# Attention's first step for batch 0 placed in the last steps of token mixing

### What does this kernel compute?

```python
# token mixing, per batch: q, k, v are projections of x (256 tokens x 256 columns)
ew, ek = exp(w_bias * local_mask), exp(k)
y = sigmoid(q) * (ew @ (ek * v)) / (ew @ ek)
h = layernorm(y @ out_w + out_b + x) * ln_g + ln_b
h = concatenate([h, txt], axis=1)
# attention on the normalised rows, causal
q, k, v = heads(norm(h) @ Wq + bq), heads(norm(h) @ Wk + bk), heads(norm(h) @ Wv + bv)
h = h + softmax(causal(q @ k.T / 4)) @ v @ Wo + bo
# feed-forward: two butterflies folded into the weights
h = h + gelu(norm(h) @ W_up + b_up) @ W_dn + b_dn
```

### Which lines change?

The turning, projecting and splitting of batch 0, and the statistics and normalisation of batch 1, move from attention into mixing's steps 17 to 19 (`BATCH + 2` is step 18). In mixing's step 18 VectorE does the residual of batch 14 and the remainder of batch 0 ahead of the quotient of batch 15. The transposed text goes to PSUM banks 3 and 4 instead of 1 and 2. The buffers are laid out in another order, so that batch 0's stack lies over mixing buffers that are free earlier; it waits for `xn_txt_ps` alone. The text values and the bias row move from attention's step 1 to step 2. The ones come from a row that three DMAs spread into the stacks, issued ahead of batch 1's stacking. The core of the diff:

```diff
 # mix_tokens: buffers
+    xn_txt = sb("xn_txt", [P, 4, D])
     x_raw = sb("x_raw", [P, 2, 2, L])
     x_hi = sb("x_hi", [P, 2, 2, L], F32R)
     x_lo = sb("x_lo", [P, 2, 2, L], F32R)
+    ek = sb("ek", [P, 2, 2, D])
+    ekv = sb("ekv", [P, 2, 2, D])
+    k.w_out = [sb(f"w_out_{x}", [P, 2, D], F32R) for x in ("hi", "lo")]
...
 # mix_tokens: scalar
             if turn.is_step(BATCH + 2):
+                k.attend_first["normalise"](act)
                 act.wait_ge(k.xn_txt_ps, 1)
-                act.activation(k.xt_txt[0][:], k.psum[:, KVB:KVB + 2], ACT.Copy).then_inc(k.xt_txt_hi, 1)
-            if turn.is_step(BATCH + 3):
-                k.attend_first["normalise"](act)
-            if turn.is_step(BATCH + 4):
-                k.attend_first["round_xt"](act)
+                act.activation(k.xt_txt[0][:], k.psum[:, TXTB:TXTB + 2], ACT.Copy).then_inc(k.xt_txt_hi, 1)
...
+            if turn.is_step(BATCH + 2):
+                k.attend_first["round_xt"](act)
+                for x in range(2):
+                    k.attend_first["leave_high"](act, x)
             if b := turn.batch(3):
                 act.wait_ge(k.y_ready, b.n + 1)
...
+            if turn.is_step(BATCH + 3):
+                k.attend_second["normalise"](act)
 # mix_tokens: vector (quotient and residual are the old code as functions)
-            if turn.is_step(BATCH + 4):
+            if turn.is_step(BATCH + 2):
+                dve.wait_ge(k.xt_txt_hi, 1)
+                dve.tensor_tensor(k.xt_txt[1][:], k.psum[:, TXTB:TXTB + 2], k.xt_txt[0][:].bitcast(F32),
+                                  ALU.subtract).then_inc(k.xt_txt_lo, 1)
+                k.attend_second["stats"](dve)
+                residual(turn.batch(4))
                 k.attend_first["rest_xt"](dve)
+                quotient(turn.batch(3))
+                return
+            if turn.is_step(BATCH + 3):
+                k.attend_first["split"](dve)
             if b := turn.batch(3):
+                quotient(b)
             if b := turn.batch(4):
+                residual(b)
 # mix_tokens: tensor
-                pe.wait_ge(k.ekv_ready, BATCH)
+                pe.wait_ge(k.y_ready, BATCH - 1)
...
+            if turn.is_step(BATCH + 2):
+                pe.wait_ge(k.ekv_ready, BATCH)
+                pe.wait_ge(k.eq_ready, BATCH)
+                k.attend_first["turn_xn"](pe)
+                for x in range(2):
+                    k.attend_first["project_qk"](pe, x)
 # mix_tokens: gpsimd
+            if turn.is_step(BATCH + 2):
+                pool.wait_ge(k.xt_txt_lo, 1)
+                k.attend_first["put_txt"](pool)
+                k.attend_second["put_txt"](pool)
+                k.attend_second["moments"](pool)
...
+            if turn.is_step(BATCH + 2):
+                moments1(turn.batch(4))
             if b := turn.batch(3):
                 pool.wait_ge(s["y_hi_ready"], b.n + 1)
...
 # attend: buffers
-    q_st = [sb(f"q_st{i}", [SR + NPARTS, NH, S], BF16) for i in range(STACKS)]
-    k_st = [sb(f"k_st{i}", [SR + NPARTS, NH, S], BF16) for i in range(STACKS)]
     rest = sb("rest", [P, 2, 2, S])
     parts = sb("parts", [P, NPARTS, 2, 2 * S], BF16)
+    stacks = [[sb(f"{x}_st{i}", [SR + NPARTS, NH, S], BF16) for x in "qk"] for i in range(STACKS)]
+    q_st, k_st = zip(*stacks)
...
 # attend: sync
+            sp.dma_start(stack[SR:SR + NPARTS], ones_row[:].unsqueeze(1).broadcast_to([NPARTS, NH, S])).then_inc(s["ones_in"], 16)
...
+                if b.n == 1:
+                    guard_mix(sp)
+                    sp.wait_ge(s["ones_set"], 1)
+                    for i in range(STACKS):
+                        spread_ones(k_st[i])
 # attend: split, called in mixing's step 19
+    def split(dve, b):
+        leave_rest(dve, b, 0)
+        split_middle(dve, b, 0)
+        leave_rest(dve, b, 1)
+        split_low(dve, b, 0)
+        split_middle(dve, b, 1)
+        split_low(dve, b, 1)
 # attend: vector (scalar, too, moves its text copy from step 1 to step 2, behind guard_mix)
-            if turn.is_step(1):
+            if turn.is_step(2):
                 dve.wait_ge(s["b_ps"], 1)
 # attend: tensor
-            if own_b:
-                turn_xn(own_b)
+            if own_b and not starts(own_b):
+                turn_xn(pe, own_b)
+            if turn.is_step(2):
+                pe.wait_ge(k.y_ready, BATCH)
+                pe.wait_ge(k.h1_ready, BATCH)
+                project_all_txt()
...
+            if own_b and not starts(own_b):
+                project_qk(pe, own_b, 0)
+                project_qk(pe, own_b, 1)
 # attend: gpsimd
-            if turn.is_step(1):
-                set_ones()
```

More of the change, by code:

```diff
@@ L161, in build @@
             k.ew = sb("ew", [P, 2, L], F32, mixing)
-            k.w_out = [sb(f"w_out_{x}", [P, 2, D], F32R, mixing) for x in ("hi", "lo")]
             mixing_phase = mix_tokens(nc, k, mixing)
@@ L488, in mix_tokens @@
     x_lo = sb("x_lo", [P, 2, 2, L], F32R)
+    ek = sb("ek", [P, 2, 2, D])
+    ekv = sb("ekv", [P, 2, 2, D])
+    k.w_out = [sb(f"w_out_{x}", [P, 2, D], F32R) for x in ("hi", "lo")]
     xt_raw = sb("xt_raw", [P, 2, 2, D])
     xtb = sb("xtb", [P, 2, D])
-    ek = sb("ek", [P, 2, 2, D])
-    ekv = sb("ekv", [P, 2, 2, D])
     eq = sb("eq", [P, 512])
@@ L505, in mix_tokens @@
     zg = sb("zg", [P, 2, D])
-    xn_txt = sb("xn_txt", [P, 4, D])
     x_loaded = [sem(f"x_loaded{i}") for i in range(2)]
@@ L518, in mix_tokens @@
     NUMB, DENB = (3, 6), (4, 7)
+    TXTB = 3
     bank = lambda i: k.psum[:, i]
@@ L593, in step, with quotient @@
                 act.activation(y_hi[:], y[:], ACT.Copy).then_inc(s["y_hi_ready"], 1)
+            if turn.is_step(BATCH + 3):
+                k.attend_second["normalise"](act)
         run_steps(step, BATCH, 5)
     def vector(dve):
+        def quotient(b):
+            dve.wait_ge(k.eq_ready, b.n + 1)
+            dve.wait_ge(s["nd_ps"], b.n + 1)
+            wait_since(dve, s["rec_ready"], b.n)
+            dve.scalar_tensor_tensor(out=den[:], in0=eq[:], scalar=1.0, in1=bank(DENB[b.parity]),
+                                     op0=ALU.add, op1=ALU.mult).then_inc(s["den_ready"], 1)
+            dve.wait_ge(s["den_ready"], b.n + 1)
+            wait_since(dve, k.y_ready, b.n)
+            dve.reciprocal(rec[:], den[:]).then_inc(s["rec_ready"], 1)
+            dve.wait_ge(s["rec_ready"], b.n + 1)
+            wait_since(dve, s["y_lo_ready"], b.n)
+            dve.tensor_tensor(y[:].rearrange("p a l -> p (a l)"), bank(NUMB[b.parity]), rec[:],
+                              ALU.mult).then_inc(k.y_ready, 1)
@@ new lines, in residual @@
+        def residual(b):
+            dve.wait_ge(s["out_ps"], b.n + 1)
+            dve.wait_ge(s["xtb_ready"], b.n + 1)
+            wait_since(dve, s["z_ready"], b.n)
+            dve.tensor_tensor(h1[:].rearrange("p t d -> p (t d)"), bank(OUTB),
+                              xtb[:].rearrange("p t d -> p (t d)"), ALU.add).then_inc(k.h1_ready, 1)
+            dve.wait_ge(k.h1_ready, b.n + 1)
+            wait_since(dve, s["mv1_ready"], b.n * 2)
+            for t in range(2):
+                dve.bn_stats(st1[:, t], h1[:, t]).then_inc(s["st1_ready"], 1)
+            dve.wait_ge(s["st1_ready"], b.n * 2 + 2)
+            wait_since(dve, s["rn1_ready"], b.n)
+            for t in range(2):
+                dve.bn_aggr(mv1[:, t], st1[:, t]).then_inc(s["mv1_ready"], 1)
@@ L605, in step @@
                 k.attend_first["rest_xt"](dve)
+                quotient(turn.batch(3))
+                return
+            if turn.is_step(BATCH + 3):
+                k.attend_first["split"](dve)
             if b := turn.batch(3):
[L608 to L619, removed]
-            if b := turn.batch(4):
[L621 to L633, removed]
@@ L688, in step, with moments1 @@
                 pe.wait_ge(k.xn_txt_ready, 1)
-                pe.wait_ge(k.ekv_ready, BATCH)
+                pe.wait_ge(k.y_ready, BATCH - 1)
                 for c in range(2):
                     for i in range(4):
-                        last = pe.transpose(k.psum[:, KVB + c, P * i:P * i + P], xn_txt[:, i, P * c:P * c + P], k.ident[:])
+                        last = pe.transpose(k.psum[:, TXTB + c, P * i:P * i + P], xn_txt[:, i, P * c:P * c + P], k.ident[:])
                 last.then_inc(k.xn_txt_ps, 1)
+            if turn.is_step(BATCH + 2):
[4 more added lines that the diff above has]
+                    k.attend_first["project_qk"](pe, x)
         run_steps(step, BATCH, 4)
     def gpsimd(pool):
+        def moments1(b):
+            pool.wait_ge(s["mv1_ready"], b.n * 2 + 2)
+            wait_since(pool, s["z_ready"], b.n)
+            pool.tensor_scalar(ve1[:], mv1[:, :, 1], 1.0, EPS, ALU.mult, ALU.add).then_inc(s["ve1_ready"], 1)
+            pool.tensor_scalar(rn1[:, :, 1], mv1[:, :, 0], -1.0, 0.0, ALU.mult, ALU.add)
+            pool.wait_ge(s["ve1_ready"], b.n + 1)
+            pool.tensor_tensor(rn1[:, :, 0], ve1[:], k.half_neg[:, 0:2], ALU.pow).then_inc(s["rstd1_ready"], 1)
```

(175 more changed lines are left out.)

### What does the profiler show before the change?

The page is one execution under the profiler, slowest core; times in us unless marked ns, Lnnn a source line. Parts: engine busy times, 40 slices in busy tenths (PEclk is TensorE's granted clock), DMA queues, the critical chain, the costliest instruction groups (busy, mean ns, idle before and its releaser), DMA issues.

```text
span 858.9 us, 17554 instructions
## 1 busy us (share of the span) xinstructions
PE 761.4 (89%) x6698; PEld 615.4 (72%) x6744; DVE 588.1 (68%) x1131; ACT 385.7 (45%) x763; POOL 365.9 (43%) x620
## 2 busy tenths in 40 slices
PE   3489999935799999999999999989789999999994
PEld 2379888835577777777777777766478988888894
DVE  6948888952867777777777777775256565565642
ACT  5724354332165555565655555644443233333330
POOL 3457999984264443444443433433422102222200
PEclk9689999967699999999999999999799999999998
DMA  7322222103333332222333323120000000000000
GB/s 252 125 62 62 69 67 62 38 1 113 84 92 91 87 88 79 70 62 76 91 91 91 86 78 83 50 75 7 3 1 25 26 26 1 26 25 26 25 25 25
DMA packets 49267, 52.91 MB, mean 62 GB/s; under 512 B 6040, under 2 KB 46752, under 8 KB 49184
## 3 DMA queue, kind: packets, MB, share of 16 engines
q1 hardware_dynamic: 49184, 51.79, 20.7%
HBM read 17.78 MB, written 5.24 MB: 27 GB/s over the span
## 4 chain that ended last, share of the span: by engine, by line
PE 62%; POOL 13%; DVE 13%; issue 7%; ACT 3%; DMA 1%; DVEq 0%; SPq 0%; POOLq 0%; ACTq 0%
PE psum L109 12%; PE psum L111 11%; PE psum L110 11%; PE psum L1276 5%; PE psum L1266 4%; PE psum L1265 3%; PE psum L1230 3%; PE psum L1218 2%; POOL y_lo L716 2%; POOL zg L707 2%; PE psum L1225 2%; POOL xtb L703 2%; PE psum L1280 2%; DVE ff_g_hi L1511 2%; PE psum L1240 2%
## 5 line engine op out<-in xcount | busy, mean ns | idle before, releaser
L1366 POOL TENSOR_SCALAR_AFFINE_SELECT prob<-prob 128x256 f32<-128x256 f32 x256 | 110.2, 440 | 79.1 <-ACT prob L925 75.2
L925 ACT ACTIVATE prob<-psum 128x448 f32<-128x448 f32 x256 | 118.6, 550 | 30.5 <-PE psum L1266 29.8
L1044 DVE TENSOR_REDUCE nmax<-psum 128x4 f32<-128x1024 f32 x64 | 78.4, 1224 | 47.7 <-PE psum L1230 47.7
L1485 ACT ACTIVATE ff_g<-psum,b_gelu 128x512 f32<-128x512 f32 x72 | 49.5, 688 | 130.4 <-PE psum L111 129.3
L1511 DVE TENSOR_SCALAR ff_g_hi<-ff_g 128x512 fp32r<-128x512 f32 x72 | 44.3, 615 | 79.1 <-ACT ff_g L1485 79.1
L109 PE MATMUL psum<-w_dn_hi,ff_g_hi 128*128 128x256 f32 x288 | 81.5, 283 | 8.3 <-DVE ff_g_lo L1513 8.3
L110 PE MATMUL psum<-w_dn_lo,ff_g_hi 128*128 128x256 f32 x288 | 80.4, 279 | 0.0
L111 PE MATMUL psum<-w_dn_hi,ff_g_lo 128*128 128x256 f32 x288 | 80.2, 279 | 0.0
L1451 POOL TENSOR_SCALAR ff_ve<-ff_mv 128x4 f32<-128x4 f32 x9 | 2.5, 279 | 151.0 <-DVE ff_mv L1417 150.9
L1266 PE MATMUL psum<-q_st,k_st 99*128 99x288 bf16 x256 | 66.0, 292 | 0.0
L831 POOL TENSOR_SCALAR xt_hi<-xt_txt_hi 128x64 fp32r<-128x64 f32 x16 | 10.0, 627 | 130.8 <-PE psum L111 130.6
(11 more groups left out here) (225 smaller groups left out, 2216.5 us busy)
## 6 DMA issues: line engine op xcount, KB each, us to landing
q_st<-parts SPq DMA_DIRECT2D x96, 144.0 KB, 2.9
k_st<-parts SPq DMA_DIRECT2D x96, 144.0 KB, 2.6
x_raw<-in_x SPq DMA_DIRECT2D x16, 256.0 KB, 2.7
xt_raw<-in_xt SPq DMA_DIRECT2D x16, 256.0 KB, 2.8
out_h<-ff_out SPq DMA_DIRECT2D x16, 256.0 KB, 2.5
v_rep<-v_txt_dram SPq DMA_DIRECT2D x16, 128.0 KB
fold_up<-in_w_exp SPq DMA_DIRECT2D x1, 1028.0 KB, 10.3
fold_dn<-in_w_con SPq DMA_DIRECT2D x1, 1024.0 KB, 5.7
```

Of the source, the lines that this page charges most:

```text
L925: act.activation(prob[:, i % HSLOTS], k.psum[:, SCORE_BANKS[i % 3], 0:W_KT1 + S], ACT.Exp).then_inc(s["exp_done"], 1)
L1044: dve.tensor_reduce(nmax[:, 1, 4 * g:4 * g + 4], k.psum[:, 1:3].rearrange("p t (h c) -> p (t h) c", h=2), AX_X, ALU.max, negate=True).then ...
L1366: pool.affine_select(out=v, in_=v, compare_op=ALU.is_ge, fill=0.0, base=0, pattern=[[0, 2], [1, P]], channel_multiplier=-1).then_inc(s["se ...
L1485: act.activation(g[:, c % 2], k.psum[:, UB[c % 2]], ACT.Gelu, bias=k.b_gelu[:, c:c + 1]).then_inc(s["g_ready"], 1)
```

### What were the times without the change?

| | before |
|---|---|
| median of 3 runs | 859.71 us (858.41 to 859.85) |
| profiled execution | 860.61 us, span 858.9 us |
| PE busy in the span | 761.4 us (89%) |
| DVE busy in the span | 588.1 us (68%) |
| mean granted PE clock | 0.951 |
| 180 to 190 us: PE busy, granted clock | 3.32 us, 0.50 |
| 190 to 200 us | 8.87 us, 0.77 |
| 200 to 210 us | 1.68 us, 0.74 |
| 210 to 220 us | 6.81 us, 0.75 |
| 220 to 230 us | 9.11 us, 0.59 |

### Did it help?

Faster: a run takes 1.6% less time than it did.

The changed kernel took 845.11 us (median of 4 runs, 845.05 to 848.63) beside 859.78 us for the kernel before on the same chip: a ratio of 0.9842, 95% interval 0.9814 to 0.9869, so 1.58% or 13.6 us faster. On a second chip the ratio was 0.9856 (0.9832 to 0.9879). The profiled execution took 848.63 us, the slowest of the four, span 846.9 us, against 860.61 and 858.9 us.

A forecast was written before the change was run, and what follows sets the result against it. No engine bounds the kernel where the change acts, only a relay of short waits. Scores would start at 206.5 instead of 220.2, gaining 13.7 us: 859.7 - 13.7 = 846.0 us, range 838 to 854.

The forecast's parts named there:

- the stretch between the phases is a relay of waits: Between mixing's end (190.46 us) and batch 0's scores (220.22): short waits, no engine bounding; 13.7 us gained there passes into the total.
- batch 15's y would end near 185 us: VectorE in mixing's last steps: y, behind the operations put ahead of it, ends near 185 instead of 176.6 us.
- mixing's tail would close 8.5 us later, near 199: End of mixing: the later y of batch 15 delays the tail's close by about 8.5 us, to near 199.
- batch 1 would be turned at about 192: TensorE at the border to attention: batch 1 turned at about 192 us, against 208.13 in the kernel before.
- text values and bias row would end about 199 and the rest take 8 us: TensorE fills until about 199; two groups of twelve projection matmuls, copies and remainder take some 8 us; scores near 206.5.
- the slow cast of 3.16 us beside GpSimd's writing: Cast beside GpSimd's writing of ones, between mixing and the scores: its 3.16 us listed among what the change removes.
- batch 1 could stay lined up behind mixing's end, for 868 us: Strongest way to slower: batch 1 keeps its 29.8 us behind a mixing end 8.5 us later; 868 us, chance of slower 0.07.

### Why the forecast of 846 us held, and where its steps were off

The changed kernel is 13.6 us faster (ratio 0.9842; medians 845.11 and 859.78 us), and the main cause is that the first scores of attention start 13.3 us earlier (14.6 us in a second trace), counted from a reciprocal of the last mixing steps that both kernels share. That takes both moves at once: batch 0's projecting and splitting into mixing's drain, and batch 1's normalisation ahead of mixing's end. With the ones spread by DMA in all four kernels, the times say so, as ratios to the kernel before timed on the same chip (worked out from all runs; the medians stand in brackets):

| | batch 1 normalised in attention's step 1 | batch 1 normalised earlier |
|---|---|---|
| batch 0 in attention | 0.9966 (858.13 us) | 0.9917 (854.53 us) |
| batch 0 in mixing's drain | 0.9917 (854.82 us) | 0.9842 and 0.9856 (845.11 and 846.78 us, two chips) |

Either move alone brings 0.49%; both together bring 1.24% or 1.10%, against a sum of 0.98%. By the medians, beyond what the ones by DMA bring alone, it is 3.6 us for batch 1's normalisation, 3.3 us for batch 0's move, and 12.4 or 9.9 us for both. Each ratio has an interval of 0.14 to 0.27% to either side, so it is the traces that show the surplus. Measured at batch 2's remainder (the low part that VectorE leaves of its transposed rows), where attention falls into its steady pace, the four stand 64.4, 61.1, 61.2 and 53.7 us (52.4 in a second trace) behind the reciprocal: 3.3 us for either, 10.7 or 12.1 for both. At the feed-forward part's first gelu it is still 3.2 and 3.3 us, and 9.6 or 10.8. Each alone runs into the wait that the other removes: with batch 1 alone early its q waits 6.81 us for batch 0's stack; with batch 0 alone early TensorE stands 11.13 us until GpSimd, held by mixing's last h_all, has done batch 1's moments. The text values' later step and the new layout come along with batch 0's move in the second line; they weren't tried by themselves.

Step by step, with the changed kernel's times as read in its trace, which runs 1.0 us late from mixing on:

- That the stretch between the phases is a relay of waits, and that what the scores gain there passes into the total: right here. It is 13.3 us at the scores, 13.7 at the last batch's remainder, 12.9 at the first gelu, and 13.6 us in the time. It isn't so of every shift: one of 2.7 us at batch 2, from putting GpSimd's ones back, was gone at the first gelu.
- That batch 15's y would end near 185 us behind the operations put ahead of it: 186.1, or 185.1 without this trace's late start.
- That mixing's tail would close 8.5 us later, near 199: 200.9, or 9.4 us later (8.9 in the second trace). Two things between y and the residual were not foreseen. ScalarE rounds y at 187.51, 1.4 us after its end, behind batch 0's high parts, so TensorE's part comes 0.5 us later. And batch 0's split meets GpSimd's two-tile operations for batches 14 and 15: three operations take 1.58, 1.53 and 1.72 us instead of 0.75, 0.46 and 0.75, just ahead of batch 15's residual, which starts at 193.2 although TensorE's part of it is done at about 192.3.
- That batch 1 would be turned at about 192: 192.3 (189.4 in the second trace).
- That text values and bias row would end about 199 and the rest take 8 us: they ended at 201.1, as TensorE was granted 0.55 of its full clock from 190 to 200 us and waited 0.72 us for batch 15's residual; the rest took 6.8 us at a granted clock of 1.00. These are two errors of opposite sign, from taking the one stage too fast and the other too slow, and that they nearly cancel is luck. In the second trace, where the clock of 190 to 200 us was 0.83, the text values and the bias row ended at 198.6 and the rest again took 6.8 us. The forecast's own terms, 199 and 8, make 207 and not the 206.5 that it went on with. Scores at 207.9 instead of 206.5, so 13.3 us gained instead of 13.7 once the late start of this trace is taken off.
- That the slow cast of 3.16 us beside GpSimd's writing is a part of what was removed: in the kernel before it is (2.9 us, ratio 0.9966 with the ones by DMA alone), but it is no separate term of the sum. In the changed kernel putting the writing back made the cast 3.48 us and moved batch 2 by 2.7 us, yet the time was 847.26 beside 846.78 us, with overlapping intervals, so that it costs anything in the total isn't shown.
- That batch 1 could stay lined up behind mixing's end, for 868 us: it does not happen, as the chain leaves mixing at batch 15's residual, 7.7 us ahead of its last h_all.

### What carries over to other kernels?

At a border between two pipelines, filling the drain with the next phase's first batch was worth 0.49% here, and 1.1 to 1.2% once the second batch was ready, too: list what the second step's first instruction on the busiest engine waits for, and move that along. Delaying the old phase's last batch by 9.4 us did not undo the gain here, since the chain of waits no longer ran through its end: it left mixing at that batch's residual, and ScalarE's copy of the text values, which still waited 2.25 us for the last h_all, was not on it. And follow a stage's saving to the last drain before crediting it to the total.

### What did the runs show of the hardware?

```profile
190.00:200.00 10.00, 9.28 (x44) 8.83 (x44) 7.56 (x21) 1.67 (x4) 7.85 (x9) 0.55 0.40 115
```

The idle alone doesn't decide it: in the second trace the same matmuls, also after 2.89 us of idle, came 0.12 us apart, and 0.21 only from 193.5 us on, after a further idle of 2.36 us. What made the difference isn't shown.
